# Attention block with relative-position bias: outputs normalised inside the attention, output projection fed by pieces of 1024 tokens

## The edit

- Key sums: ScalarE copies one half of GpSimd's sums to PSUM (`copy_acc`), VectorE adds the other half (`add_halves`), and PE adds over the partitions with a matrix of ones of 128 x 64, so that every sum stands in 64 rows. VectorE inverts them in two parts (`invert`) and multiplies the group's outputs (`normalise`) before they are stored. No sums or inverses go to DRAM.
- The output weights are loaded and split during the last tile of the projection, stored as two parts, and loaded again in the last head.
- Outputs and x are loaded in pieces of 1024 tokens, in one DMA each, with full rows of all 8 heads (`o_scratch` has another layout). The first piece of both and the second of x are loaded, and the first tile is split, during the last groups. The first output tile is projected ahead of the last group's key sums.
- The output is stored in four parts for each tile instead of one.

```diff
@@ -76,7 +76,10 @@
 BIAS_ORDER = (2, 1, 0, 3, 4)
 BIAS_AT, BIAS_PER = (1, 0), 2
-SUM_BATCH = 3
+
+
+COPY_BATCH, HALF_BATCH, SUM_BATCH, INV_BATCH = 2, 3, 3, 4
+INV_PARTS = 2
 OUT_BANK, SUM_BANK, MAX_BANK = 6, 7, 4
 ADDS = NP - 1
@@ -117,9 +120,8 @@
         q_dram = nc.dram_tensor("q_scratch", [NIT, 2, D, S], F32).ap()
         k_dram = nc.dram_tensor("k_scratch", [NIT, 2, D, S], F32).ap()
         v_dram = nc.dram_tensor("v_scratch", [HEADS, B, S, D], F32).ap()
-        o_dram = nc.dram_tensor("o_scratch", [NIT, D, S + 16], F32).ap()
-        sum_dram = nc.dram_tensor("sum_scratch", [B, HEADS, S], F32).ap()
-        inv_dram = nc.dram_tensor("inv_scratch", [B, HEADS, S], F32).ap()
+        o_dram = nc.dram_tensor("o_scratch", [B, HEADS, D, S + 16], F32).ap()
+        wo_dram = nc.dram_tensor("wo_scratch", [2, 128, CT, C], F32).ap()
         rows_dram = nc.dram_tensor("rows_scratch", [ROW_TABLES, D, WR * CB], F32).ap()
...
-            o_in = [sb("o_in0", [128, CT, TT], F32, three)]
...
@@ -288,6 +293,7 @@
                 eng.wait_ge(v_stored[s], VST0 + 16 * B * NTT)
             for par in range(2):
                 eng.wait_ge(rows_stored[par], 16 * ROW_PAIRS * ROW_PARTS // 2)
+            eng.wait_ge(wo_stored, 32)
         block = ctx.enter_context(nc.Block())
@@ -325,6 +331,9 @@
                 load_pair(p)
             def store(n, b, t, par, following):
+                if n == NTT + 2:
+                    sp.wait_ge(x_lo_done, NTT)
+                    sp.dma_start(wo_raw, w_out.rearrange("(c p) n -> p c n", p=128)).then_inc(wo_raw_in, 16)
                 for m in range(8):
                     sp.wait_ge(lo_done, LO0 + 8 * n + m + 1)
                     dram = q_dram if m < 4 else k_dram
@@ -344,6 +353,9 @@
                     ).then_inc(v_stored[s], 16)
             over_tiles(store)
+            sp.wait_ge(wo_lo_done, 1)
+            sp.dma_start(wo_dram[0], x_hi[:, 0].bitcast(F32)).then_inc(wo_stored, 16)
+            sp.dma_start(wo_dram[1], x_lo[:, 0].bitcast(F32)).then_inc(wo_stored, 16)
             projection_over(sp)
             def load_k(h, b, c):
@@ -393,27 +405,10 @@
             def store_o(h, gg):
-                sp.wait_ge(o_joined, HG * h + gg + 1)
-                it, g = h * B + gg // NG, gg % NG
-                sp.dma_start(o_dram[it, :, g * GQ:(g + 1) * GQ], o_sum[:]
+                sp.wait_ge(o_normed, 2 * (HG * h + gg + 1))
+                head, b, g = h + gg // HG, gg // NG % B, gg % NG
+                sp.dma_start(o_dram[b, bass.ds(head, 1), :, g * GQ:(g + 1) * GQ].rearrange("h d n -> (h d) n"), o_norm[:]
                              ).then_inc(o_stored, 16)
-
-            def store_sums(h, gg):
...
@@ -433,24 +428,15 @@
             for t in range(GT):
                 set_max_row(0, 0, t)
-            def load_o(n):
-                b, t, par = n // NTT, n % NTT, n % 2
-                for c in range(CT):
-                    for hh in range(2):
-                        sp.dma_start(o_in[par][hh * D:(hh + 1) * D, c],
-                                     o_dram[(2 * c + hh) * B + b, :, t * TT:(t + 1) * TT]).then_inc(o_loaded[par], 16)
-
-            def load_inv(n):
-                b, t, par = n // NTT, n % NTT, n % 2
-                for hh in range(2):
-                    sp.dma_start(inv_bc[par][hh * D:(hh + 1) * D],
-                                 inv_dram[b].rearrange("(c k) s -> k c s", k=2)[hh][:, t * TT:(t + 1) * TT]
-                                 .unsqueeze(0).to_broadcast([D, CT, TT])).then_inc(inv_loaded[par], 16)
-
-            def load_x(n):
-                b, t, par = n // NTT, n % NTT, n % 2
-                sp.dma_start(x_in[:, par], xT[b, :, t * TT:(t + 1) * TT].rearrange("(c p) n -> p c n", p=128)
-                             ).then_inc(x_in_loaded[par], 16)
+            def load_o(i):
+                b, at = divmod(i * T2, S)
+                sp.dma_start(o_in[i % 2][:], o_dram[b].rearrange("h d s -> (h d) s")[:, at:at + T2].rearrange(
+                    "(c p) n -> p c n", p=128)).then_inc(o_loaded[i % 2], 16)
+
+            def load_x(i):
+                b, at = divmod(i * T2, S)
+                sp.dma_start(x_in[i % 2][:], xT[b, :, at:at + T2].rearrange("(c p) n -> p c n", p=128)
+                             ).then_inc(x_in_loaded[i % 2], 16)
             def head(h, odd, first, last):
                 for gg in range(HG):
@@ -466,8 +452,8 @@
                         load_q_hi(h, gg + 2)
                     if to_come > 0:
                         set_max_row(h, gg + 1, 0)
-                    if not (first and gg == 0):
-                        store_o(h, gg - 1)
...
@@ -491,14 +477,18 @@
                     if gg == 0 and not first:
                         load_rows(h, 3)
                         load_rows(h, 4)
+                    if last and gg == 2:
+
+                        sp.wait_ge(unit_maxed, NU * HG * (HEADS - 1))
+                        sp.dma_start(wo_hi[:].bitcast(F32), wo_dram[0]).then_inc(wo_in, 16)
+                        sp.dma_start(wo_lo[:].bitcast(F32), wo_dram[1]).then_inc(wo_in, 16)
+                        load_x(0)
+                    if last and gg == 8:
+                        sp.wait_ge(o_stored, 16 * (HG * (HEADS - 1) + T2 // GQ))
+                        load_o(0)
                     if last and gg == HG - 1:
-
                         sp.wait_ge(unit_maxed, NU * NGROUPS)
-                        sp.dma_start(wo_sb[:], w_out.rearrange("(c p) n -> p c n", p=128)).then_inc(wo_loaded, 16)
-                        sp.wait_ge(inv_stored, 16)
-                        load_inv(0)
-                        sp.wait_ge(o_stored, 16 * (NGROUPS - NG))
-                        load_o(0)
+                        load_x(1)
                     reload = g == NG - 1 and not (last and b == 1)
                     if reload:
                         c = BLOCKS[gg][0]
...
@@ -527,36 +511,28 @@
                         load_k(nh, nb, BLOCKS[gg][2])
             over_heads(sp, head)
-            store_o(HEADS - 1, HG - 1)
-            store_sums(HEADS - 1, HG - 1)
-            load_sums(1, NGROUPS)
-
-            sp.wait_ge(exp_done, NP * NGROUPS)
-            sp.wait_ge(pair_used, NP * NGROUPS)
-            sp.wait_ge(sums_ready, NGROUPS)
-            sp.wait_ge(pool_added, ADDS * NGROUPS)
-            for par in range(2):
-                sp.wait_ge(max_row_in[par], 16 * GT * NGROUPS // 2)
+            store_o(HEADS - 1, HG - 2)
+
+            sp.wait_ge(pair_filled, NP * NGROUPS)
+            sp.wait_ge(o_stored, 16 * (HG * (HEADS - 1) + 2 * T2 // GQ))
             load_o(1)
-            load_inv(1)
-            load_x(0)
-            load_x(1)
-            store_inv(1)
-            sp.wait_ge(o_stored, 16 * NGROUPS)
-            sp.wait_ge(inv_stored, 32)
             for n in range(NT3):
                 b, t, par = n // NTT, n % NTT, n % 2
-                if n + 2 < NT3:
-                    sp.wait_ge(o_scaled, n + 1)
-                    load_o(n + 2)
-                    load_inv(n + 2)
-                sp.wait_ge(out_added, CT * (n + 1))
-                sp.dma_start(outT[b, :, t * TT:(t + 1) * TT].rearrange("(c p) n -> p c n", p=128),
-                             y_out[:, par]).then_inc(out_stored[par], 16)
-                if n + 2 < NT3:
-                    load_x(n + 2)
+                for m in range(CT):
+                    sp.wait_ge(out_added, CT * n + m + 1)
+                    sp.dma_start(outT[b, m * 128:(m + 1) * 128, t * TT:(t + 1) * TT], y_out[:, par, m, :]
+                                 ).then_inc(out_stored[par], 16)
+                if n == 0:
+                    store_o(HEADS - 1, HG - 1)
+                i = n // 2 + 2
+                if par == 1 and i < NT3 // 2:
+
+                    sp.wait_ge(o_lo_done, n + 1)
+                    sp.wait_ge(o_stored, 16 * NGROUPS)
+                    load_o(i)
+                    load_x(i)
             for par in range(2):
...
@@ -686,13 +662,11 @@
             def key_sums(h, gg):
                 G = HG * h + gg
-                pe.wait_ge(pool_added, ADDS * (G + 1))
-                wait(pe, sum_staged, G)
+                pe.wait_ge(acc_halved, G + 1)
                 for half in range(2):
-                    for t in range(GT):
-                        mm = nc.tensor.matmul(ps_x[t * 32:(t + 1) * 32, :], ones[:],
-                                              acc[:, half, t * 128:(t + 1) * 128], start=(half == 0),
-                                              stop=(half == 1))
+                    n = GQ // 2
+                    mm = nc.tensor.matmul(ps_x[half * D:(half + 1) * D, :], ones[:], acc_h[:, half * n:(half + 1) * n],
+                                          start=True, stop=True)
                 mm.then_inc(sums_ready, 1)
             for w in range(LEAD):
@@ -722,15 +696,16 @@
             over_heads(pe, head)
             products(HEADS - 1, HG - 1, NP - 2)
             products(HEADS - 1, HG - 1, NP - 1)
```

(196 more changed lines are left out.)

35 lines of the change are left out of this document (11 added, 24 removed).

## The program it belongs to

```python
def _L0_conv_ref(x, w_qkv, w_out, rel_row_tab, rel_col_tab):
    b, h, w, d = x.shape
    s = h * w
    qkv = (x.reshape(b, s, d) @ w_qkv).reshape(b, s, 3, N_HEADS, HEAD_DIM)
    q, k, v = jnp.transpose(qkv, (2, 0, 3, 1, 4))
    attn = jnp.einsum('bhqd,bhkd->bhqk', q, k) * HEAD_DIM ** (-0.5)
    attn = attn + _rel_bias(rel_row_tab, rel_col_tab, h, w)[None]
    attn = softmax(attn, axis=-1)
    out = jnp.einsum('bhqk,bhkd->bhqd', attn, v)
    out = jnp.transpose(out, (0, 2, 1, 3)).reshape(b, s, d)
    return (out @ w_out).reshape(b, h, w, d)

x = x + _L0_conv_ref(_gn(x), w_qkv, w_out, rel_row_tab, rel_col_tab)   # _gn: 32 groups
```

## The kernel as it stood

| | before |
|---|---|
| median of the timed runs | 3302.92 us |
| the profiled execution's own time | 3311.51 us |
| its span | 3309.7 us |
| PE busy | 3155.9 us (95%) |
| GpSimd (POOL) busy | 2614.5 us (79%) |
| VectorE (DVE) busy | 1830.9 us (55%) |
| ScalarE (ACT) busy | 1724.3 us (52%) |

### Its profile

How to read it: one execution, slowest core, us unless ns; L and a number is a source line. 1 busy time by engine, 2 the same in 40 slices (tenths; PEclk the granted TensorE clock), 3 DMA queues, 4 the chain that set the end, 5 groups by cost and what they waited for, 6 DMA issues and landing times. The chain is left out here.

```text
span 3309.7 us, 64209 instructions
## 1 busy us (share of the span) xinstructions
PE 3155.9 (95%) x22280; PEld 1976.7 (60%) x22280; DVE 1830.9 (55%) x3177; ACT 1724.3 (52%) x2163; POOL 2614.5 (79%) x1166
## 2 busy tenths in 40 slices
PE   4999969999999999999999999999999999999577
PEld 3888845555555555555555555555555555555356
DVE  6444435555555555555555555555555555555144
ACT  2333316754675477547754774477457744444211
POOL 0222229999999999999999999999999999999500
PEclk9999979999999999999999999999999999999898
DMA  5888861112111211121112111212130213010498
GB/s 224 226 227 219 229 153 30 49 35 73 30 49 36 73 30 51 39 71 33 49 36 73 30 51 36 74 30 56 35 76 21 58 32 75 20 50 19 117 284 228
DMA packets 284004, 275.23 MB, mean 83 GB/s; under 512 B 181648, under 2 KB 192912, under 8 KB 282640
## 3 DMA queue, kind: packets, MB, share of 16 engines
q1 hardware_dynamic: 283664, 270.89, 31.1%
HBM read 163.77 MB, written 106.82 MB: 82 GB/s over the span
## 5 line engine op out<-in xcount | busy, mean ns | idle before, releaser
L900 POOL TENSOR_TENSOR acc_p<-acc_p,pT 128x1024 f32<-128x1024 f32 x864 | 2058.6, 2383 | 84.5 <-POOL acc_p L900 3.4
L1031 DVE CUSTOM_DVE_ANT_0 junk<-ps,bias 128x1024 bf16<-128x1024 f32 x1152 | 1410.1, 1225 | 1068.7 <-PE ps L618 1063.2
L805 ACT ACTIVATE pT<-ps 128x1024 f32<-128x1024 f32 x1152 | 1118.3, 1022 | 939.7 <-PE ps L663 917.9
L682 PE MATMUL ps<-pT,v_sb 128*64 128x512 f32 x4608 | 1115.5, 605 | 0.0
L663 PE MATMUL ps<-q_rows,rows 63*128 63x256 f32 x4608 | 915.7, 279 | 0.0
L652 PE MATMUL ps<-q_hi,k_st 64*128 64x512 f32 x2304 | 907.1, 394 | 5.6 <-DMA q_rows<-neg_max 4.1
L654 PE MATMUL ps<-q_hi,k_st 64*128 64x512 f32 x2304 | 911.1, 395 | 0.0
L656 PE MATMUL ps<-q_rows,k_st 64*128 64x512 f32 x2304 | 903.9, 392 | 0.0
L663 PEld LDWEIGHTS ps<-q_rows,rows 63*128 63x128 f32 x4608 | 862.0, 187 | 2.0
L618 PEld LDWEIGHTS ps<-k_max,q_hi 64*128 64x128 f32 x2304 | 295.4, 185 | 448.8 <-DVE maxes L1031 376.4
L682 PEld LDWEIGHTS ps<-pT,v_sb 128*64 128x64 f32 x4608 | 279.4, 136 | 470.7 <-issue 321.7
(11 more groups left out here) (66 smaller groups left out, 1828.9 us busy)
## 6 DMA issues: line engine op xcount, KB each, us to landing
q_scratch<-qk_stage SPq DMA_DIRECT2D x96, 256.0 KB, 4.1
k_scratch<-qk_stage SPq DMA_DIRECT2D x96, 256.0 KB, 4.2
q_hi<-q_scratch SPq DMA_DIRECT2D x192, 128.0 KB, 2.8
k_st<-k_scratch SPq DMA_DIRECT2D x48, 512.0 KB, 3.7
rows_scratch<-pieces SPq DMA_DIRECT2D x80, 224.0 KB, 4.0
rows<-rows_scratch SPq DMA_DIRECT2D x40, 448.0 KB, 4.9
x_sb<-in_xT SPq DMA_DIRECT2D x8, 1536.0 KB, 10.4
v_scratch<-v_stage SPq DMA_DIRECT2D x48, 256.0 KB, 4.0
```

The source lines that it names most:

```text
L682: mm = nc.tensor.matmul(ps_o[half * D:(half + 1) * D, :], v_sb[:, j, :], pT[:, pair_buffer(at, s), half, :], start=(s == 0), stop=(s == NP ...
L805: nc.scalar.activation(pT[:, pair_buffer(gg, s)], ps[:, bank:bank + 2, :], ACT.Exp).then_inc(exp_done, 1)
L900: nc.gpsimd.tensor_tensor(dst[:], src, pT[:, pair_buffer(gg, s)], ALU.add).then_inc(pool_added, 1)
L1031: nc.vector.tensor_tensor_reduce(out=junk[:, c, :], in0=banks.rearrange("p a n -> p (a n)"), in1=bias[:, (odd + gl // HG) % 2, cb - c + NC ...
```

## A guess before measuring

GpSimd was taken to pace the kernel up to the output projection, and DMA the last 202 us, nearly tied with PE after the change. Saving 63 us, less 9 and 3, gave 51 from 3303: 3252 us, range 3234 to 3276.

## Timing with the edit

New time over old: 0.984, so faster.

The changed kernel takes 3252.61 us (median of 4 runs, 3248.70 to 3253.56) against 3303.55 us before (median of 4, 3298.79 to 3316.14). The ratio is 0.984, with a 95% interval of 0.9815 to 0.9865: 51 us faster, at the predicted 3252 us.

What follows compares the result with a forecast made beforehand.

Steps and rivals of the forecast that it cites:

- The output stage: From GpSimd's last addition to the end: DMA bounds it before, removing the broadcast cuts 202 us to 139, saving 63.
- The 11 tiles: Output projection left for PE after tile 0 is prepared early: about 11.2 us each, taken as 126 us.
- near tie: Output projection: two tiles move 6.3 MB, 23 us at 275 GB/s, nearly equal to PE's about 11.2 us per tile.
- The chain ahead of them: Last group's copy, halves, sums, addition of x, inverse and multiply before the remaining output tiles: 8 us.
- the last store: Kernel end, behind the output tiles: 5 us to the last store.
- The first tile prepared early: Tile 0 of the output projection is prepared during the attention, leaving PE 11 tiles.
- The weights' stores: End of the projection: storing the split output weights, 2.1 MB at 211 GB/s or a little more, costs about 9 us.
- Longer additions: Attention: 3 us allowed for GpSimd's additions getting a little longer.
- GpSimd paces the attention: Attention: GpSimd waits for nobody, so shorter key sums gain nothing and about 4 us new work per group is hidden.
- The prediction's strongest rival: Attention: copies waiting for GpSimd's last addition delay exps, 1.5 us in 96 groups, about 3348 us; slower by over 0.2%: 0.09.
- The sum: Whole kernel: 63 us saved at the end, less 9 and 3, so 51 us from 3303.

## Looking back

### Why the prediction was right

The main cause: before, every output tile loaded its inverses repeated in 64 partitions, 12.6 MB in all. With the loads of outputs and x and the stores of the result they filled the DMA engines (share 1.05 in the output stage) and made TensorE wait. The change takes that traffic away. The kernel before, with only the inverses' loads left out from the third tile on (these tiles are then multiplied by the inverses of others), took 3263.65 us against 3306.15, 42.5 us less: most of the change's 51 us. It also reads 10.5 MB less from HBM (153.3 instead of 163.8), which is all the repeated rows of ten tiles. The changed kernel with the same traffic put back, to a buffer that nobody reads, took 3267.85 us against 3252.61. Of these 15.2 us about 7 are a wait for the last such load at the very end; TensorE's own part of the stage grew by 10.0 us. That is less than the old kernel lost by the broadcast; the changed one has more slack in its DMA engines, which would explain it, but no run tests that.

- **The output stage, forecast 139 us instead of 202; it measured 131.0.** The bound was named rightly, DMA before and TensorE after, and each term was a little too large. The 11 tiles took 121.4 us instead of 126, since two tiles' bytes were not a near tie with two tiles' matmuls: the DMA share was 0.78 to 0.85 in full swing. The forecast divided the bytes by 275 GB/s, the rate of the old kernel, while the engines moved about 300 GB/s without being full, and up to 361 when filled. With the old loads it would have been a tie: the old kernel without the broadcast moved 293 GB/s at a share of 0.98. The chain ahead of them took 6.4 us instead of 8, the last store 3.3 instead of 5. Of the 71 us saved, the broadcast is 48 (201.9 to 153.7 us in the old kernel without it). The remaining 23 are a shorter way to the first matmul behind the additions (15.9 to 6.4 us), one tile fewer (132.4 to 121.4) and the shorter end (5.4 to 3.3).
- **The first tile prepared early.** With the first tile prepared late instead, the output stage grew by 13.6 us and the whole kernel by 7.2. The difference is mainly the 4.1 us by which GpSimd's last additions are then shorter (below).
- **The weights' stores, forecast 9 us; they cost 5.6.** They are two 1 MB stores behind the last stores of v, and GpSimd left the projection at 453.94 us instead of 448.36. Issued in the middle of the last tile, they cost nothing: 448.13 us, and 3245.46 us in all.
- **Longer additions, forecast 3 us; they cost 4.1, and not in the way that was forecast.** I had spread them over the attention; between 1000 and 2000 us an addition took 2384 ns in both kernels. All of it came in the last group, where VectorE's two low splits (the subtractions that make the low parts of the first two output tiles, 128x2048, both operands in SBUF) ran beside GpSimd: nine additions took 26.48 us, since two of them took 4.43 and 4.26 us. With the splits moved behind the additions all nine took 22.32 us. The Trainium skill says so in "SBUF — State Buffer", section Terms: the port pair that VectorE and GpSimd share is an exclusive lock for the whole instruction. The trace agrees: the addition that started 0.07 us behind a split grew by 2.05 us, and the split that started inside an addition took 4.00 us instead of 2.29, with the next addition held up in turn. By the section "SBUF: two separate sides" of the same page a VectorE operation takes the pair where it has two SBUF inputs; the new operations inside the attention each read PSUM, and there the additions did not grow.
- **GpSimd paces the attention, so TensorE's shorter key sums gain nothing and new work on VectorE and ScalarE is free.** This held: 280 us more of VectorE work, and the same 26.8 us of gaps between GpSimd's additions in 1000 us. With the two splits moved behind them, the additions of the whole attention took 2618.4 us, to the tenth what it took before the change, although all the new work inside the groups was there. The prediction's strongest rival was a wait of ScalarE's new copy for GpSimd's last addition, which would hold up the exps and cost 96 us. The wait was there, in 33 of 37 groups, 2.9 us at most, but it only shortened a lead that was longer than needed.
- **The sum.** It forecast 63 less 9 less 3, so 51 us. The traces have 70.9 less 5.6, 4.1 and 3.3 of a way to the first addition that varies from run to run, so 57.9 us, and the medians 51 us, because the traced execution of before was 8 us above its median. If those 8 us lie in the output stage, the median gain there is near the 63 that was forecast; no trace shows it. That the sum hit to the microsecond is partly luck: its terms erred in both directions.
- **What the prediction left out.** The number and the shape of the loads mattered too. With one load of outputs for a tile in place of eight, and the same bytes, the old kernel took 3290.34 us, 15.8 less. Yet with the inverses gone and all eight loads kept, TensorE did not wait at all. So the issues cost something only where the broadcast had filled the engines. How the 15.8 us divide between shorter issue and the better rate of a wide load stays open. The Trainium skill, "DMA: Bandwidth & Descriptors", section Rules for kernel authors, advises to coalesce many small transfers into a large one; this run agrees, with eight loads of 128 KB against one of 1 MB.
- **The pieces of 1024 tokens** brought nothing: with the loads split in two the kernel took 3251.52 us.

### What to carry to other kernels

Look for traffic that repeats one row in many partitions: it costs the DMA engines what full data costs (here 42.5 us for the repeated rows of ten tiles, 10.5 MB). If the sums can be made in all the rows that need them where they arise (here by a matrix of ones 64 wide instead of 32, and inverses on an engine with time to spare), the traffic and its round trip go. Decide what is free by the engine that never waits: work on others hides beside it, unless it reads both operands from SBUF on VectorE while GpSimd is that engine. Stores that a stage's crossing waits for belong ahead of the last ones in the queue.

### What the hardware did that was not expected

- The rate of full DMA engines is not one number. In stretches of 20 us at a share of 1.01 to 1.06 they moved 260 to 301 GB/s in the old output stage, 271 to 330 GB/s with the eight loads merged, and 317 to 361 GB/s in the changed kernel with the broadcast put back. The old kernel without the broadcast moved 293 GB/s at 0.98, and the changed kernel 299 GB/s at 0.81, with the same bytes for a tile. So a share near 1 says neither how much more could be moved nor that anyone waits: without the broadcast TensorE did not wait at 0.98. What sets the rate was not tried further.
- A subtraction of 128x2048 on VectorE with both operands in SBUF lengthened the GpSimd addition that started just behind it from 2.38 to 4.43 us, and itself took 4.00 us instead of 2.29 when it started inside one.
- Splitting the loads into rows of 2 KB instead of 4 KB left the DMA share at 0.82 to 0.86 (0.78 to 0.85 before that).
